# VectorE's order in the node stage of a GNN layer: the gamma product's halves between the steps of the new x

### What does this kernel compute?

```python
h = jnp.concatenate([x[row], x[col]], axis=-1)
msgs = jax.nn.silu(h @ W1.T + b1) @ W2.T + b2
agg = segment_sum(msgs, row) / (cnt + 1e-08)
gi = agg @ w_ih.T + b_ih
gh = x @ w_hh.T + b_hh
r = sigmoid(i_r + h_r)
z = sigmoid(i_z + h_z)
n = tanh(i_n + r * h_n)
x_new = (1.0 - z) * n + z * x
y = gamma * (x_new - mean(x_new)) / sqrt(var(x_new) + 1e-05) + beta
out = layernorm(x + y)
```

### Which lines change?

The gamma product is split into its two halves, as two parts of VectorE's list. The first half stands between the difference and the product with z, the second between that product and the sum. The first half of the pair and the second wait for the same semaphore value; the second tells the others that `tg` is done. The operations and their number stay the same.

```diff
-            def scale_gamma(q, u):
+            def scale_gamma(q, u, h):
                 dve.wait_ge(S["n_a1"], q + 1)
-                for h in range(2):
-                    last = nc.vector.scalar_tensor_tensor(
-                        out=tg[:, u % 2, h * D:(h + 1) * D], in0=xn[:, u, h * D:(h + 1) * D],
-                        scalar=ag1[:, u, h, 0:1], in1=gammab[:, :], op0=ALU.subtract, op1=ALU.mult)
-                last.then_inc(S["n_tg"], 1)
+                return nc.vector.scalar_tensor_tensor(
+                    out=tg[:, u % 2, h * D:(h + 1) * D], in0=xn[:, u, h * D:(h + 1) * D],
+                    scalar=ag1[:, u, h, 0:1], in1=gammab[:, :], op0=ALU.subtract, op1=ALU.mult)
+
+            def scale_gamma0(q, u):
+                scale_gamma(q, u, 0)
+
+            def scale_gamma1(q, u):
+                scale_gamma(q, u, 1).then_inc(S["n_tg"], 1)
...
             node_turns(dve, ((gated_h, -1), (aggregate1, -2), (n_input, -1), (shift, -7), (var_eps2, -5), (var_eps1, -2), (residual, -4), (minus_mean, -4),
-                             (subtract_n, -1), (z_diff, -1), (x_new, -1), (one_hot, 2), (scale_gamma, -3), (stats1, -1)),
+                             (subtract_n, -1), (scale_gamma0, -3), (z_diff, -1), (scale_gamma1, -3), (x_new, -1), (one_hot, 2), (stats1, -1)),
                        first=-2, last=7)
```

### What did one profiled run look like?

One profiled execution on the slowest core, in us unless ns is written; L12 is line 12 of the kernel. 1 busy time (PEld: TensorE's weight loads), 2 busy tenths in 40 slices (PEclk: granted clock), 3 DMA queues, 4 the chain that ended last, 5 costly groups with the idle time before them and its releaser, 6 DMA issues.

```text
span 2331.7 us, 48260 instructions
## 1 busy us (share of the span) xinstructions
PE 2169.8 (93%) x10620; PEld 1660.7 (71%) x10620; DVE 1968.0 (84%) x6321; ACT 1534.3 (66%) x3158; POOL 1759.6 (75%) x1824
## 2 busy tenths in 40 slices
PE   6989899988988999969999999999999999999995
PEld 4777777767777777747777777777777777777774
DVE  6767676766776776749999999999999999999998
ACT  3444444444443444447888888888888888888887
POOL 5666666655666666458888888888888888888885
PEclk9999999999999999989999999999999999999998
DMA  5666666655666666566777777677777776777764
GB/s 163 228 221 227 219 220 226 221 201 207 226 221 208 222 216 215 212 235 196 249 236 248 245 243 248 239 242 240 241 235 243 244 242 234 244 246 239 245 234 139
DMA packets 206646, 528.21 MB, mean 227 GB/s; under 512 B 58696, under 2 KB 67680, under 8 KB 206608
## 3 DMA queue, kind: packets, MB, share of 16 engines
q1 hardware_dynamic: 124168, 320.62, 39.1%
q0 software_dynamic: 81600, 206.79, 27.3%
q10 hardware_dynamic: 840, 0.40, 0.1%
HBM read 475.46 MB, written 207.08 MB: 293 GB/s over the span
## 4 chain that ended last, share of the span: by engine, by line
DVE 30%; PE 26%; issue 20%; DMA 7%; another core or an unknown queue 6%; POOL 6%; ACT 3%; SPq 1%; DVEq 1%; POOLq 0%; ACTq 0%
PE banks L1097 23%; DMA xts<-in_xt 6%; DVE uu L1050 4%; DVE diff L1022 4%; DVE tg L1039 4%; DVE st L1075 4%; DVE zd L1027 3%; PE banks L1112 3%; DVE oh L1002 2%; POOL mg L394 2%; POOL xb L521 2%; DVE msg L785 1%; DVE npre L1016 1%; DVE nmr L1070 1%
## 5 line engine op out<-in xcount | busy, mean ns | idle before, releaser
L1097 PE MATMUL banks<-whh,xts 128*128 128x512 f32 (+1 forms) x1568 | 561.1, 485 | 0.0
L394 POOL DMA_INDIRECT mg<-messages,rows_now x392 | 449.5, 1147 | 95.7 <-issue 87.2
L593 ACT ACTIVATE msg<-banks 128x512 fp32r<-128x512 f32 (+1 forms) x392 | 186.4, 493 | 317.1 <-PE banks L1097 186.9
L1097 PEld LDWEIGHTS banks<-whh,xts 128*128 128x128 f32 x1568 | 269.2, 189 | 151.6 <-issue 141.1
L394 POOL DMA_INDIRECT xsrc<-in_x,src_now x196 | 192.5, 982 | 229.2 <-remote 104.6
L1097 PE MATMUL banks<-mg,oh 128*128 128x512 f32 (+1 forms) x1568 | 322.3, 348 | 25.6 <-DMA mg<-messages,rows_now 20.1
L1097 PE MATMUL banks<-wsh,silh 128*128 128x512 f32 (+1 forms) x784 | 275.9, 352 | 74.3 <-DVE msg L785 71.0
L664 ACT ACTIVATE banks<-banks,rcount 128x768 f32<-128x768 f32 x392 | 326.3, 871 | 26.1 <-PE banks L1097 15.3
L1097 PEld LDWEIGHTS banks<-mg,oh 128*128 128x128 f32 x1568 | 253.3, 189 | 122.0 <-issue 87.2
L785 DVE TENSOR_TENSOR msg<-banks,msg 128x512 fp32r<-128x512 f32 (+1 forms) x392 | 203.9, 552 | 153.7 <-ACT msg L593 104.7
L1097 PE MATMUL banks<-wsh,sill 128*128 128x512 f32 (+1 forms) x784 | 270.9, 346 | 0.0
(11 more groups left out here) (141 smaller groups left out, 5488.6 us busy)
## 6 DMA issues: line engine op xcount, KB each, us to landing
messages<-msg SPq DMA_DIRECT2D x196, 772.0 KB
xts<-in_xt SPq DMA_DIRECT2D x196, 256.0 KB
xs<-in_x SPq DMA_DIRECT2D x196, 256.0 KB
out_y<-yy SPq DMA_DIRECT2D x196, 256.0 KB
near<-tile_blocks SPq DMA_DIRECT2D x49, 128.0 KB
mg<-messages,rows_now POOLq DMA_INDIRECT x392
xsrc<-in_x,src_now POOLq DMA_INDIRECT x196
xdst<-in_x,dst_now POOLq DMA_INDIRECT x196
```

Source lines behind the costliest of these rows:

```text
L394: nc.gpsimd.indirect_dma_start(out=dst_tile, out_offset=None, in_=rows, in_offset=bass.IndirectOffsetOnAxis(ap=table, axis=0), bounds_chec ...
L593: nc.scalar.activation(msg[:, u % EU, n0:n1], p_g[:, part, 0:n1 - n0], ACT.Copy).then_inc(e_gh[part], 1)
L1097: return nc.tensor.matmul(out_, lhsT, rhs, start=start, stop=stop, skip_group_check=skip)
```

### How fast was the old version?

| quantity | value |
|---|---|
| median of 3 runs | 2206.29 us (2204.58 to 2206.34) |
| span of the profiled execution | 2331.7 us |
| busy share: TensorE / VectorE / GpSimd / ScalarE | 93% / 84% / 75% / 66% |
| mean granted clock of TensorE | 0.979 of full speed |

### What was expected?

VectorE was taken to bound the node stage, with TensorE close behind. Of 50 us saved on VectorE, TensorE's slack would let through about 20, taken as 17, giving 2189 us, range 2166 to 2209 us.

### Faster or slower?

Slower: a run takes 1.6% more time than it did.

The changed kernel took 2241.48 us (median of 4 runs), against 2205.43 us for the kernel before beside it: a ratio of 1.0161 (95% interval 1.0149 to 1.0173), 36 us slower. The prediction was 2189 us.

A forecast was written before the change was run, and what follows sets the result against it.

The forecast's parts named there:

- each of the two dependent steps costs about 0.13 us more than an independent neighbour: VectorE, node stage: product and sum, each waiting on the operation before, start 0.72 and 0.73 us apart; the independent one-hot 0.60.
- the change saves about 0.25 us of VectorE's time in a step: VectorE, node stage: filling the gaps between dependent operations saves about 0.25 us in a step, 50 us in 196 steps.
- some 0.4 us sooner; I expect no price for it: GpSimd: the gamma product ends earlier, so x_lo starts some 0.4 us sooner, at no expected cost.
- the strongest way to a slower kernel: Earlier x_lo stretches VectorE's long SBUF operations, plus extra queue wait: 0.1 us in a step gives 2226 us; slower overall 0.11.
- The additional wait on VectorE's queue: VectorE's queue: the extra wait adds to x_lo's stretching, within the 0.1 us in a step of the slower case.
- VectorE sets the pace: Node stage: VectorE leads by a little without idle time, TensorE close behind; TensorE's segment sum waits for VectorE's npre.
- TensorE lets through only its slack of about 0.1 us in a step: Node stage: of VectorE's 50 us only TensorE's slack, about 0.1 us in each of 196 steps, shows: about 20 us.
- Timed executions are 5% faster than the profiled one, so TensorE may already be the limit there: Timed executions: TensorE may already limit them, so the gain was taken as 17 us rather than 20.

### Why was the prediction wrong?

The prediction said faster, 2189 us; the kernel became 1.6% slower, 2241.48 us against 2205.43.

**The main cause.** The gamma product's end is what GpSimd waits for before `x_lo`, its subtraction of `xl`. With the halves moved up, that signal comes before VectorE's one-hot (the matrix of zeros and ones for the segment products) instead of after it, and `xl` runs against the one-hot. Both read two operands from SBUF, and one holds the other up: the one-hot takes 963 ns instead of 415, and ends 0.28 us after `xl` ends. The node step grew from 6.52 to 6.72 us, 39 us in 196 steps. With `x_lo` alone put back behind the one-hot, in the new order, the one-hot took 413 ns and the kernel 2206.3 us. With `x_lo` alone released early, in the old order, the one-hot took 963 ns and the kernel 2479.57 us. With only the one-hot moved ahead of the difference, out of `xl`'s way, the kernel took 2174.16 us.

**That each of the two dependent steps costs about 0.13 us more than an independent neighbour, and that the change saves about 0.25 us of VectorE's time in a step: right.** Difference, product, sum and both gamma halves took 2.85 us before, up to the operation behind them, and 2.61 us after.

**That GpSimd's `x_lo` starts "some 0.4 us sooner; I expect no price for it": the step that failed.** The collision was foreseen: the prediction named it as the strongest way to a slower kernel, at 0.1 us in a step. It costs 0.56 us from the one-hot's start to the next operation. The 0.4 us was mis-sized too: counted from the difference, the gamma product ends 1.18 us sooner and `xl` starts 0.90 us sooner (2.59 us after it instead of 3.49) in the steps compared. At 0.4 us sooner it would have started at 3.09 us, behind the one-hot, whose new place is 2.61 us after the difference and which takes 0.42 us when free. The timeline before showed what to ask: `xl` ran there only while VectorE took statistics, which have one SBUF operand, or the gated product, which reads PSUM. Which operation of VectorE comes under `xl` after the move was not looked at. The additional wait on VectorE's queue, which that price was to include, does not show: with it, and with `xl` behind the one-hot or the one-hot moved away, the kernels took 2206.3 and 2174.16 us.

The Trainium skill, "SBUF — State Buffer", section "Who interferes with whom", says that a VectorE instruction with two SBUF inputs contends with a GpSimd instruction that reads SBUF, and that whichever starts first makes the other block. The traces agree: the one-hot at 963 ns behind `xl`, `xl` at 0.97 us when it starts under the sum, the gamma halves at 982 ns on average behind GpSimd's addition of beta, `xb`, in the kernel before with `x_lo` released early. One pair differs, and there the measurement decides: in the kernel before, GpSimd's power `rs` reads two SBUF operands and had started before the one-hot, and the one-hot still took 0.42 us.

**That VectorE sets the pace, and that TensorE lets through only its slack of about 0.1 us in a step: the mechanism was right, the size was not.** The prediction took the slack from the four 256-column products ahead of the segment products, estimated at 0.85 to 0.95 of the 1.00 us between their start and that of the segment products. In the kernel with `x_lo` behind the one-hot and the small product `nmr` moved behind the residual sums there is a step in which the segment products need not wait, and they follow after 0.67 us. What counts is when the products behind them start: 2.26 us after the 256-column products in that step, 2.27 and 2.26 us with the one-hot moved ahead of the difference, 2.46 us before. So TensorE had about 0.2 us of slack. The kernel with the one-hot moved gained 31 us, where the prediction expected at most about 20, and even there the segment products started 0.14 us after the end of `npre`, the sum of VectorE that they wait for, as before the change.

**"Timed executions are 5% faster than the profiled one, so TensorE may already be the limit there": a wrong reading.** The profiled execution was long in its edge stage, about 1049 us against 896 us in the profile after. Its node steps of 6.52 us were not slow, as the kernel with `x_lo` put back behind the one-hot shows: it has the same 6.52 us in a profiled span of 2206.2 us.

**What stays open.** With `x_lo` behind the one-hot the order's 0.24 us were lost again, and the kernel came out level with the one before. There `nmr`, a product of two values on a partition, took 491 ns instead of 246 and ended when `xb` did; moved behind the residual sums, it took 220 ns and the kernel 2188.35 us. That is a little over half of the way to the kernel with the one-hot moved, 2174.16 us; what holds the rest was not separated.

### What carries over to other kernels?

A semaphore that carries no data between two operations is a timing device: before moving the operation that signals it, list what waits on it, and lay the waiter's new place over the timeline of the other engine. Between VectorE and GpSimd look at each pair of operations that will overlap: two SBUF operands on VectorE against a GpSimd subtraction cost the one-hot about 0.55 us in every step here, while statistics of one operand (0.41 us before and after) and a product from PSUM (0.66 us) ran beside GpSimd's work unharmed. Filling dependent steps with independent work is worth about 0.12 us for each step filled, but only with such overlaps kept out.

### What did the runs show of the hardware that was not expected?

- A small operation is held up as well as a long one: `nmr`, a product of two values on a partition, took 0.65 us in a step in which it ended with `xb`, and 0.15 us when free. In the kernel before it already took 0.30 us and ended with `xb`.
- Not every GpSimd operation does this. In the kernel before, the power of four values on a partition (`rs`, 1.38 us from 2007.29) covered the whole one-hot, which still took 0.42 us. The profile's spans on GpSimd are rough.
